# Causal mask by TensorE products in place of GpSimd selections, with new stage orders on every engine

### Which function is being tuned?

```python
att = jnp.einsum('bhtd,bhsd->bhts', q, k) * (1.0 / math.sqrt(D))
m = jnp.tril(jnp.ones((T, T)))
keep_col = cols % STEP_DIM != STEP_DIM - 1
att = jnp.where(m * keep_col[None, :] == 0, -jnp.inf, att)
att = jax.nn.softmax(att, axis=-1)
y = jnp.einsum('bhts,bhsd->bhtd', att, v)
```

### Which lines change?

The scores of the second pass get a mask of -1e30 over the diagonal by two products more for each head, of `sorted_ident` and a new tile `mask_k`, added in PSUM ahead of the exponential. GpSimd's stages `f_x` and their semaphore are dropped, and `f_v` waits for the exponential itself. The two blocks of probabilities of a head change places, and the second has 126 columns in place of 128. All lists of stages are new.

```diff
 # PLAN, the list of TensorE and what of the others is spoken of
-    "gpsimd": [("f_x6", 2), ("f_x7", 2), ("g_r", 3), ("f_r", 1), ("f_x0", 1), ("f_x1", 1), ("f_x2", 1),
-               ("f_x3", 1), ("g_p", 2), ("f_x4", 1), ("f_x5", 1)],
+    "gpsimd": [("g_r", 2), ("f_r", 0), ("g_p", 1)],
...
-    "tensor": [("f_a5", 1), ("ff_b", 2), ("g_b6", 3), ("f_m", 1), ("g_v0", 3), ("g_b7", 3), ("f_w", 1),
-               ("f_b0", 1), ("f_b1", 1), ("tok_s", 0), ("g_t", 2), ("f_b2", 1), ("g_q", 2), ("f_b3", 1),
-               ("g_k", 2), ("f_b4", 1), ("f_b5", 1), ("tok_h", 0), ("f_b6", 1), ("f_v0", 1), ("g_sq", 2),
-               ("g_v1", 3), ("f_b7", 1), ("g_w", 2), ("g_n0", 3), ("g_n1", 3), ("g_a0", 2), ("f_v1", 1),
-               ("g_u", 3), ("g_a1", 2), ("g_a2", 2), ("g_o", 3), ("g_a3", 2), ("f_t", 0), ("g_b0", 2),
-               ("f_n0", 1), ("g_b1", 2), ("g_a4", 2), ("f_n1", 1), ("f_q", 0), ("g_b2", 2), ("g_a5", 2),
-               ("f_k", 0), ("f_u", 1), ("g_a6", 2), ("g_t2", 3), ("g_a7", 2), ("f_o", 1), ("g_b3", 2),
-               ("moe0", 3), ("moe1", 3), ("g_near", 2), ("g_b4", 2), ("f_t2", 1), ("f_a0", 0), ("f_a1", 0),
-               ("count", 3), ("ff_a0", 1), ("f_a2", 0), ("g_b5", 2), ("ff_a1", 1), ("f_a3", 0), ("ff_a2", 1),
-               ("ff_a3", 1), ("f_a4", 0)],
+    "tensor": [("ff_b", 2), ("f_a2", 1), ("f_a3", 1), ("g_v0", 3), ("g_b6", 3), ("tok_s", 0), ("f_a4", 1),
+               ("f_a5", 1), ("g_t", 2), ("g_b7", 3), ("f_m", 1), ("g_q", 2), ("g_k", 2), ("tok_h", 0),
+               ("f_b0", 1), ("f_b1", 1), ("g_w", 2), ("f_b2", 1), ("f_b3", 1), ("g_sq", 2), ("g_v1", 3),
+               ("f_w", 1), ("f_b4", 1), ("g_n0", 3), ("f_b5", 1), ("g_n1", 3), ("g_a0", 2), ("g_a1", 2),
+               ("f_v0", 1), ("g_a2", 2), ("f_b6", 1), ("g_u", 3), ("f_b7", 1), ("g_a3", 2), ("g_o", 3),
+               ("g_b0", 2), ("g_a4", 2), ("f_v1", 1), ("g_a5", 2), ("g_b1", 2), ("f_n0", 1), ("f_n1", 1),
+               ("f_t", 0), ("g_a6", 2), ("g_a7", 2), ("f_u", 1), ("f_q", 0), ("g_b2", 2), ("f_o", 1),
+               ("g_near", 2), ("g_t2", 3), ("f_k", 0), ("g_b3", 2), ("moe0", 3), ("moe1", 3), ("g_b4", 2),
+               ("f_t2", 1), ("g_b5", 2), ("ff_a0", 1), ("count", 3), ("ff_a1", 1), ("ff_a2", 1), ("ff_a3", 1),
+               ("f_a0", 0), ("f_a1", 0)],
...
+            for t, base, pattern in ((mask_k[:, 0:KEPT], 0, [[4, P // 4], [1, 3]]), (mask_k[:, KEPT:P], 3, [[4, P // 4]])):
+                step(po.affine_select(out=t, in_=t, compare_op=ALU.is_ge, fill=NEG, base=base,
+                                      pattern=pattern, channel_multiplier=-1))
...
-                if stage.startswith("f_x"):
-
-                    n2 = int(stage[3:])
-                    slot = 2 * n2 % NPF
-                    po.wait_ge(sf.pr.sem, sf.pr.at(b, n2 + 1))
-                    settled(po)
-                    for h in range(2):
-                        blocks = fpr[:, slot + h, 0:2 * P].rearrange("p (n t) -> p n t", n=2)
-                        for base, step_, t in ((0, 1, blocks[:, :, 0:KEPT]), (2, 3, blocks[:, :, KEPT:P])):
-                            ins = po.affine_select(out=t, in_=t, compare_op=ALU.is_ge, fill=0.0, base=base,
-                                                   pattern=[[0, 2], [step_, t.shape[2]]], channel_multiplier=-1)
-                    ins.then_inc(f_masked.sem, 1)
...
-                    ac.activation(fpr[:, slot:slot + 2, :], sco.bank(stage)[0:KEPT, :, 0:TW], ACT.Exp, scale=HD ** -0.5).then_inc(sf.pr.sem, 1)
+                    ac.activation(fpr[:, slot:slot + 2, :], sco.bank(stage)[0:KEPT, :, 0:TS + TS1], ACT.Exp, scale=HD ** -0.5).then_inc(sf.pr.sem, 1)
...
-                        pe.matmul(o[:, P:TW], f.K[:, h, 0:KEPT], f.Q[:, h, 0:TS], start=True, stop=True)
-                        mm = pe.matmul(o[:, 0:P], f.K[:, h, P:P + KEPT], f.Q[:, h, P:TP], start=True, stop=True)
+                        pe.matmul(o[:, 0:TS], f.K[:, h, 0:KEPT], f.Q[:, h, 0:TS], start=True, stop=False, skip_group_check=True)
+                        pe.matmul(o[:, 0:P], sorted_ident[:, 0:KEPT], mask_k[:, :], start=False, stop=True, skip_group_check=True)
+                        pe.matmul(o[:, TS:TS + TS1], f.K[:, h, P:P + KEPT], f.Q[:, h, P:TS], start=True, stop=False, skip_group_check=True)
+                        mm = pe.matmul(o[:, TS:TS + TS1], sorted_ident[:, 0:KEPT], mask_k[:, 0:TS1], start=False, stop=True, skip_group_check=True)
...
-                    if layer is f:
-                        pe.wait_ge(f_masked.sem, f_masked.at(b, 4 * n4 + 4))
-                    else:
-                        pe.wait_ge(sg.pr.sem, sg.pr.at(b, 4 * n4 + 4))
+                    pe.wait_ge(sig.pr.sem, sig.pr.at(b, 4 * n4 + 4))
```

More of the change, by code:

```diff
@@ L53 @@
 TOKEN_HALVES = ((0, 126), (126, T))
-TW = TS + P
 ROWM = 3 * HD
@@ L75 @@
     "sync": [("tok_x", 0), ("f_m", 1), ("g_q", 2), ("g_k", 2), ("g_ql", 2), ("g_kl", 2), ("g_sq", 2),
-             ("f_q", 0), ("f_k", 0), ("f_ql", 0), ("f_kl", 0), ("g_near", 2), ("g_nb", 2), ("out", 3)],
[9 rows of a table removed]
-               ("f_o", 1), ("g_m", 2), ("g_near", 2), ("g_b4", 2), ("f_t2", 1), ("route", 3), ("g_d1", 2),
[11 rows of a table removed]
-    "vector": [("g_d3", 3), ("f_a4", 1), ("f_a5", 1), ("ff_b", 2), ("g_s", 2), ("g_y", 2), ("f_w", 1),
[6 rows of a table removed]
+             ("f_q", 0), ("g_near", 2), ("g_nb", 2), ("f_k", 0), ("f_ql", 0), ("f_kl", 0), ("out", 3)],
+    "gpsimd": [("g_r", 2), ("f_r", 0), ("g_p", 1)],
[7 rows of a table added]
+               ("g_m", 2), ("g_b2", 2), ("g_near", 2), ("g_t2", 3), ("f_o", 1), ("f_k", 0), ("g_b3", 2),
+               ("g_d2", 2), ("f_t2", 1), ("g_b4", 2), ("route", 3)],
+    "tensor": [("ff_b", 2), ("f_a2", 1), ("f_a3", 1), ("g_v0", 3), ("g_b6", 3), ("tok_s", 0), ("f_a4", 1),
+               ("f_a5", 1), ("g_t", 2), ("g_b7", 3), ("f_m", 1), ("g_q", 2), ("g_k", 2), ("tok_h", 0),
[4 rows of a table added]
+               ("f_t", 0), ("g_a6", 2), ("g_a7", 2), ("f_u", 1), ("f_q", 0), ("g_b2", 2), ("f_o", 1),
+               ("g_near", 2), ("g_t2", 3), ("f_k", 0), ("g_b3", 2), ("moe0", 3), ("moe1", 3), ("g_b4", 2),
+               ("f_t2", 1), ("g_b5", 2), ("ff_a0", 1), ("count", 3), ("ff_a1", 1), ("ff_a2", 1), ("ff_a3", 1),
+               ("f_a0", 0), ("f_a1", 0)],
+    "vector": [("f_a2", 1), ("g_s", 2), ("f_a3", 1), ("g_y", 2), ("f_a4", 1), ("f_a5", 1), ("g_d5", 3),
+               ("g_d6", 3), ("g_q", 2), ("g_k", 2), ("g_d7", 3), ("tok_h", 0), ("g_sq", 2), ("f_y", 0),
+               ("g_w", 2), ("f_w", 1), ("g_n0", 3), ("g_n1", 3), ("g_a0", 2), ("g_a1", 2), ("g_a2", 2),
+               ("g_a3", 2), ("g_o", 3), ("g_a4", 2), ("g_a5", 2), ("f_n0", 1), ("f_n1", 1), ("g_a6", 2),
+               ("g_a7", 2), ("g_m", 2), ("g_z", 3), ("f_q", 0), ("f_o", 1), ("f_z", 1), ("f_k", 0), ("moe0", 3),
+               ("moe1", 3), ("route", 3), ("g_d0", 2), ("g_d1", 2), ("count", 3), ("g_d2", 2), ("g_d3", 2),
+               ("g_d4", 2), ("f_a0", 0), ("f_a1", 0), ("ff_b", 1)],
 }
@@ L254, in build @@
         ident, sorted_ident = sb("ident", [P, P]), sb("sorted_ident", [P, P], BF16)
-        mask_q = sb("mask_q", [P, KEPT], BF16)
+        mask_q, mask_k = sb("mask_q", [P, KEPT], BF16), sb("mask_k", [P, P], BF16)
         tri, ones = sb("tri", [P, P], BF16), sb("ones", [P, P], BF16)
@@ L286, in build @@
         NPF, NPG = 12, 12
-        fpr = sb("fpr", [KEPT, NPF, TW])
+        fpr = sb("fpr", [KEPT, NPF, TS + TS1])
         gpr = sb("gpr", [P, NPG, 2 * T])
@@ L349, in build @@
         f_h2b = signal("f_out16", 1)
-        f_masked = signal("f_masked", NH // 2)
         g_stack = signal("g_stack", 10, 16)
@@ L382, in build @@
         val.readers = {f"{h}_v{n}": (s.pv, n + 1) for h, s in (("f", sf), ("g", sg)) for n in range(2)}
-        SMALL = 20
+        SMALL = 23
         settles = sem("settles")
@@ L576, in settle @@
                 po.wait_ge(made, n)
-            for t in (zeros, ident, sorted_ident, mask_q, heads_of, lead, epsc):
+            for t in (zeros, ident, sorted_ident, mask_q, mask_k, heads_of, lead, epsc):
                 step(po.memset(t[:], EPS if t is epsc else 0.0))
@@ L855, in values @@
                             slot = h % NPF
-                            args = ((o[:, 0:TS], layer.V[0:KEPT, 0, h, :], probs[:, slot, P:TW]) if m == 0 else
-                                    (o[:, P:TS], layer.V[0:KEPT, 1, h, :], probs[:, slot, 0:TS1]))
+                            args = ((o[:, 0:TS], layer.V[0:KEPT, 0, h, :], probs[:, slot, 0:TS]) if m == 0 else
+                                    (o[:, P:TS], layer.V[0:KEPT, 1, h, :], probs[:, slot, TS:TS + TS1]))
                         else:
```

### Where does the old version spend its time?

How to read it: one execution, slowest core, us unless ns; L and a number is a source line. 1 busy time by engine, 2 the same in 40 slices (tenths; PEclk the granted TensorE clock), 3 DMA queues, 4 the chain that set the end, 5 groups by cost and what they waited for, 6 DMA issues and landing times.

```text
span 1052.7 us, 23966 instructions
## 1 busy us (share of the span) xinstructions
PE 927.2 (88%) x7913; PEld 729.8 (69%) x7915; DVE 783.7 (74%) x1714; ACT 713.3 (68%) x1249; POOL 248.4 (24%) x600
## 2 busy tenths in 40 slices
PE   8769799999999999999999999999999999887734
PEld 4547587778777777777787777877777777665412
DVE  5244777979697987879797978879797979675642
ACT  1124486778779596867788695968677886857470
POOL 2112213040504032230405041321404050410000
PEclk9899999999999999999999999999999999998965
DMA  3830312323232123223232321232232323201110
GB/s 87 199 43 17 46 51 38 85 31 89 31 77 41 31 72 46 62 31 89 31 89 31 76 43 31 68 47 64 31 89 31 89 32 74 37 3 52 30 50 10
DMA packets 50986, 57.24 MB, mean 54 GB/s; under 512 B 7666, under 2 KB 46604, under 8 KB 50956
## 3 DMA queue, kind: packets, MB, share of 16 engines
q1 hardware_dynamic: 50956, 56.86, 26.3%
HBM read 26.73 MB, written 4.24 MB: 29 GB/s over the span
## 4 chain that ended last, share of the span: by engine, by line
PE 43%; ACT 18%; DVE 18%; issue 17%; DMA 2%; SPq 1%; POOL 0%; DVEq 0%; ACTq 0%; POOLq 0%
PE bank L1032 10%; PE bank L825 7%; PE bank L862 6%; ACT gpr L765 5%; ACT fpr L742 3%; PE bank L1041 3%; PE pair L959 3%; DVE g_ext L1219 3%; PE bank L843 2%; PE pair L947 2%; PE bank L834 2%; ACT gpr L762 2%; DVE g_stats L1124 2%; PE bank L1009 1%; PE pair L941 1%
## 5 line engine op out<-in xcount | busy, mean ns | idle before, releaser
L616 POOL TENSOR_SCALAR_AFFINE_SELECT fpr<-fpr 96x192 f32<-96x192 f32 (+1 forms) x512 | 168.9, 369 | 122.8 <-ACT fpr L742 122.8
L759 ACT ACTIVATE gpr<-pair 128x1004 f32<-128x1004 f32 x128 | 127.4, 1009 | 90.2 <-PE pair L991 87.3
L1231 DVE SCALAR_TENSOR_TENSOR gpr<-gpr,nearb 128x1004 f32<-128x1004 f32 x128 | 158.4, 1279 | 33.9 <-ACT gpr L762 26.3
L1219 DVE TENSOR_REDUCE g_ext<-pair 128x4 f32<-128x1004 f32 x128 | 150.0, 1195 | 15.0 <-PE pair L959 15.0
L765 ACT ACTIVATE gpr<-gpr 128x1004 f32<-128x1004 f32 x128 | 129.5, 1069 | 5.2 <-DVE gpr L1231 5.0
L762 ACT ACTIVATE gpr<-gpr 128x1004 f32<-128x1004 f32 x128 | 128.0, 1038 | 0.0
L1032 PE MATMUL bank<-f_yt,w 128*128 128x251 f32 x512 | 119.9, 384 | 0.0
L627 POOL TENSOR_TENSOR g_hb<-g_h,row_go 128x512 f32<-128x512 f32 x16 | 20.3, 1270 | 396.5 <-DVE res L1304 396.5
L742 ACT ACTIVATE fpr<-pair 96x764 f32<-96x764 f32 x128 | 100.8, 814 | 5.7 <-PE pair L981 5.3
L1032 PEld LDWEIGHTS bank<-f_yt,w 128*128 128x128 f32 x512 | 95.0, 193 | 9.4
L991 PE MATMUL pair<-g_Q,g_K 128*128 128x251 f16 x512 | 77.3, 274 | 7.1 <-ACT gpr L759 5.1
(11 more groups left out here) (206 smaller groups left out, 2010.9 us busy)
## 6 DMA issues: line engine op xcount, KB each, us to landing
nearb<-near_scratch SPq DMA_DIRECT2D x32, 502.0 KB, 5.0
f_Q<-f_qh SPq DMA_DIRECT2D x32, 128.0 KB, 3.4
f_K<-f_kh SPq DMA_DIRECT2D x32, 128.0 KB, 3.8
g_Q<-g_qh SPq DMA_DIRECT2D x32, 128.0 KB, 3.5
g_K<-g_kh SPq DMA_DIRECT2D x32, 128.0 KB, 4.2
xs<-in_x SPq DMA_DIRECT2D x16, 128.0 KB
f_Q<-f_ql SPq DMA_DIRECT2D x16, 128.0 KB, 4.3
f_K<-f_kl SPq DMA_DIRECT2D x16, 128.0 KB, 4.6
```

What stands on the lines that cost most here:

```text
L616: ins = po.affine_select(out=t, in_=t, compare_op=ALU.is_ge, fill=0.0, base=base, pattern=[[0, 2], [step_, t.shape[2]]], channel_multiplie ...
L759: ac.activation(slots, sco.bank(stage)[:, :, 0:2 * T], ACT.Ln).then_inc(g_log.sem, 1)
L1219: ve.tensor_reduce(g.ext[:, :, 2 * n2:2 * n2 + 2].rearrange("p k j -> p j k"), sco.bank(stage)[:, :, 0:2 * T].rearrange("p h (k t) -> p h ...
L1231: ve.scalar_tensor_tensor(t, t, CLOSEST, shift[:, None, :].to_broadcast([P, 2, 2 * T]), ALU.max, ALU.subtract).then_inc(g_shift.sem, 1)
```

### How fast was the old version?

| | before |
|---|---|
| median of 3 runs | 1057.5 us (1057.04 to 1057.59) |
| profiled execution | 1054.41 us, span 1052.7 us |
| TensorE (PE) busy | 927.2 us, 88%, 7913 instructions |
| VectorE (DVE) busy | 783.7 us, 74% |
| ScalarE (ACT) busy | 713.3 us, 68% |
| GpSimd (POOL) busy | 248.4 us, 24%, 600 instructions |
| granted clock, mean | 0.963 |

### Did it help?

The edit cost 3.5% of the run time.

The kernel after takes 1094.69 us (median of 4, 1091.02 to 1096.56), against 1057.27 us for the kernel before on the same chip: a ratio of 1.035, with a 95% interval of 1.0321 to 1.038. That is 37.4 us slower, above the range that was predicted.

What follows compares the result with a forecast made beforehand. TensorE, about 95% busy, was taken to set the pace. 1057.5 + 28 (mask products) - 17 (new order) - 3 (selections and ends) gave about 1066 us, range 1037 to 1087 us.

Steps and rivals of the forecast that it cites:

- What bounds the kernel: In the steady stretch TensorE sets the pace, busy about 95%, against 84% for VectorE and 77% for ScalarE.
- Removing GpSimd's selections is worth next to nothing: GpSimd's selections, 168.9 us of busy time, are not on the path; removing them wins at most 6 us, probably less.
- the 3.0 and 2.8 us: Two waits of TensorE and its weight loads for GpSimd's selections, counted over the whole run.
- The mask products cost 28 us: Second causal pass: two more products a head, about 0.055 us each, 1.76 us a batch, 28 us in all.
- The new order wins a net 1.1 us a batch, 17 us in all: The new order fills some TensorE waits and opens others, a net gain of 1.1 us a batch.
- The waits named: Waits of TensorE with a named releaser, 2.7 us in one period, some of which the new order should fill.
- the one on the eviction of the causal layer's values: TensorE's wait before the distance layer's second values product, 0.5 us, which the new order should fill.
- the one on the transposed input of the queries: TensorE's wait for the queries' transposed input, 0.5 us, which should get a longer filler.
- the wait opened at the transpose of the row maxima: A wait the new order opens: this transpose comes close behind two reductions of 0.95 us.

### Why was the prediction wrong?

The forecast was slower, and it is slower, but by 37.4 us where about 9 were forecast and 1087 us was the upper bound.

**What bounds the kernel: right for the kernel before, not carried through.** TensorE, busy for 95% of the steady stretch, was taken as the pace, and a batch as TensorE's work and its small waits. In the kernel after the pace is set by a loop over the DMA queue, in which one batch's nearest distances and their broadcast go ahead of the next batch's key loads: the chain that ended last runs over a DMA for 17% of the span, against 2% before.

**Removing GpSimd's selections is worth next to nothing: not contradicted.** TensorE had waited for them once, just before 60.07 us; the 3.0 and 2.8 us that the forecast added up are this one wait, seen on the rows of the weight loads and of the products, so about 3 us was the most to win. In the old orders, dropping the selections and adding the products together cost 6.5 us; no run dropped the selections alone.

**The mask products cost 28 us: the duration was right, the term was too large.** Each holds TensorE for 0.05 to 0.06 us, 1.76 us a batch, as forecast. But with the stage orders of before, the products in place of the selections cost only 6.5 us (1055.74 to 1062.22 us), in part because they filled waits that TensorE had anyway: its waits for the exponentials that empty the score banks, 4.4 us from 300 to 800 us, were off the list, and those for the transposed input of the queries fell from 4.1 to 1.6 us. In the new orders, taking the products out won 26.3 us (1094.69 to 1068.43 us). The wait of 2 us a batch that closes the loop was as long with them as without. About 1.0 us a batch of this is the products' own time; another 9 us or so is that the clock, of which below, fell in 11 batches with them and in 5 without.

**The new order wins a net 1.1 us a batch, 17 us in all: this step failed.** With the mask by products in both, the new orders took 1094.69 us and the old ones 1062.22 us: the term was a loss of 32.5 us. The waits named were in fact closed: the one on the eviction of the causal layer's values and the one on the transposed input of the queries are both gone from TensorE's list, and the wait opened at the transpose of the row maxima is only 0.3 us a batch. With the broadcast made small, mask and new orders together take 1049.28 us, 12.9 us less than the mask in the old orders with the full broadcast; how much a small broadcast would win in the old orders was not measured. But the order of the DMA queue, which is part of the change, had no term in the sum. There the new list has the broadcast of the nearest distances, 2 x 502 KB, ahead of the loads of the causal keys:

```diff
-             ("f_q", 0), ("f_k", 0), ("f_ql", 0), ("f_kl", 0), ("g_near", 2), ("g_nb", 2), ("out", 3)],
+             ("f_q", 0), ("g_near", 2), ("g_nb", 2), ("f_k", 0), ("f_ql", 0), ("f_kl", 0), ("out", 3)],
```

This is the main cause of the loss. The last key load takes 9.7 us to land in place of 4.6, and TensorE stands about 2 us a batch for it. With the broadcast cut to an eighth of its bytes and all else as it is, the load lands in 4.5 us and the kernel takes 1049.3 us, 45.4 us less and more than the whole loss. VectorE's instructions that read the broadcast are no faster for it, 1323 against 1324 ns, and the landing of the broadcast is nowhere on the chain that ended last of the kernel after, so the gain is put down to the key load. Transfers issued later on the same queue came out behind the bytes ahead of them. The Trainium skill says on its page "DMA: Bandwidth & Descriptors", in "Queues, rings and completion order", that each DMA engine takes a ring's descriptors in order; the 9.7 and 4.5 us of this case agree with it.

**A term was missing: the clock.** The granted clock was 1.00 in the steady stretch before, and the forecast took it as fixed. Behind the wait it falls to 0.50, 1.2 GHz, for about 3.5 us in 11 of the 16 batches, and the 16 quantised products of the feed-forward layer that follow take 3.20 us (at 394.36 us) in place of 1.78. With 8 products that compute nothing in the wait the clock stayed at 1.00 and the kernel took 1078.1 us. So of the 45.4 us some 12 to 17 are the clock. The rest, close to 2 us a batch (59.4 us with the wait filled, 57.5 us with the broadcast made small), goes with the wait itself. The Trainium skill, on its page "TensorE: Matmul & The Clock Gate", in "What's actually happening", says that a gate passes half or all of the clock's pulses by how busy TensorE has lately been; the 0.50 behind the idle stretch and the 1.00 with that stretch filled agree with it.

**What holds the broadcast in its new place.** VectorE's new list has the first two users of the broadcast ahead of `count`, a stage of the expert routing that empties a bank for TensorE. With the DMA queue's old order put back alone, VectorE waited 8.1 us a batch for the broadcast, TensorE 5.4 us behind it, and the kernel took 1158.2 us. So the lists hang together. Whether a third order has the gain without the wait was not tried.

### What carries over to other kernels?

When a change reorders all engines, read the list of the DMA queue first: set the kilobytes that now stand ahead of each load against its time from issue to landing, and ask which engine is the first to need it. Price added work by where it falls: the same products cost 6.5 us where they partly filled waits (the dropped selections included), and 26.3 us inside a loop closed by a DMA, with the clock falls that came with them. A wait of 2 us on a full TensorE can be paid twice, so look at the granted clock in the microseconds behind it.

### What was not expected of the hardware?

An idle stretch of 1.96 us on TensorE, in a kernel in which it is otherwise 95% busy, was followed by a fall of the granted clock to 0.50. The fall did not come in every batch, and the length of the wait alone does not tell when: behind a wait of 1.62 us (ended at 514.97 us in the kernel after) the clock stayed at 1.00, and with the mask left out of the new orders it stayed at 1.00 behind waits of 2.05 and 2.07 us too. There batches of about 58.6 and about 60.1 us come in no fixed pattern, and the long ones are just those in which the clock fell; the step of 1.5 us is close to the 1.4 us that the quantised product loses at half the clock. And products that compute nothing made the kernel after faster, by 16.6 us between the medians.
